# A four-image state-space, attention and expert kernel: two of three running sums by accumulating DMAs, one half product on VectorE, and other banks for the first image's rows

**Profiler page.** How to read it: one execution, slowest core, us unless ns; L and a number is a source line. 1 busy time by engine, 2 the same in 40 slices (tenths; PEclk the granted TensorE clock), 3 DMA queues, 4 the chain that set the end, 5 groups by cost and what they waited for, 6 DMA issues and landing times.

```text
span 4461.8 us, 26460 instructions
## 1 busy us (share of the span) xinstructions
PE 3525.3 (79%) x8961; PEld 1635.8 (37%) x9068; DVE 3294.7 (74%) x2096; ACT 2019.8 (45%) x2086; POOL 3082.3 (69%) x1423
## 2 busy tenths in 40 slices
PE   5656555557799998476898989376999997889999
PEld 2222222225334333244443433154343433644444
DVE  6898888889788888989788888898788886210000
ACT  2434244344465656453565656344566554211111
POOL 3787677789788988788789988798799885000000
PEclk8777777778799999778899999687999998989999
DMA  2111111101122233201232332111232231012222
GB/s 81 48 47 43 43 42 53 48 34 59 64 95 94 95 101 104 65 34 59 72 102 93 103 101 95 53 34 55 90 109 95 101 102 65 22 36 78 71 77 71
DMA packets 79295, 316.23 MB, mean 71 GB/s; under 512 B 9116, under 2 KB 16172, under 8 KB 79160
## 3 DMA queue, kind: packets, MB, share of 16 engines
q1 hardware_dynamic: 79160, 314.53, 20.9%
HBM read 306.57 MB, written 7.93 MB: 70 GB/s over the span
## 4 chain that ended last, share of the span: by engine, by line
PE 35%; DVE 28%; POOL 14%; ACT 12%; issue 10%; another core or an unknown queue 0%; DMA 0%; POOLq 0%; SPq 0%; DVEq 0%; ACTq 0%
DVE h L927 16%; PE ps L1428 12%; PE ps L1446 10%; POOL acc L513 7%; POOL h L497 7%; DVE dbu L912 5%; ACT ps L603 4%; PE ps L1176 3%; PE ps L1295 3%; ACT L603 2%; ACT hid L722 2%; DVE dtu L903 1%; ACT L722 1%; PE ps L1218 1%; PE ps L1355 1%
## 5 line engine op out<-in xcount | busy, mean ns | idle before, releaser
L497 POOL TENSOR_TENSOR h<-h,cbc 128x1024 f32<-128x1024 f32 (+1 forms) x768 | 1577.6, 2057 | 542.0 <-DVE h L927 538.3
L927 DVE TENSOR_TENSOR_SCAN h<-ps,dbu 128x1024 f32<-128x1024 f32 x768 | 1755.9, 2286 | 168.4 <-ACT ps L603 140.4
L513 POOL TENSOR_TENSOR acc<-acc,h 128x1024 f32<-128x1024 f32 x620 | 1471.6, 2386 | 123.7 <-DVE h L938 63.1
L603 ACT ACTIVATE ps<-dt,ch 128x1024 f32<-128x1024 f32 x768 | 858.9, 1118 | 1505.7 <-DVE h L927 1503.7
L1446 PE MATMUL ps<-hid,ring 128*128 128x512 f32 x2304 | 1077.3, 610 | 7.6 <-ACT gvar L565 5.4
L1428 PE MATMUL ps<-xln,ring 128*128 128x512 f32 x2304 | 1055.9, 604 | 34.3 <-ACT dt L593 23.7
L912 DVE TENSOR_TENSOR dbu<-dtu,ps 128x1536 f32<-128x1536 f32 (+2 forms) x576 | 898.8, 1560 | 206.6 <-PE ps L1261 174.6
L1428 PEld LDWEIGHTS ps<-xln,ring 128*128 128x128 f32 x2304 | 445.4, 194 | 566.6 <-issue 526.1
L1446 PEld LDWEIGHTS ps<-hid,ring 128*128 128x128 f32 x2304 | 445.7, 195 | 537.2 <-issue 506.0
L722 ACT ACTIVATE hid<-ps,b_sb 128x512 f32<-128x512 f32 x384 | 256.8, 686 | 455.4 <-PE ps L1428 453.7
L1261 PE MATMUL ps<-bcs,sel 128*128 128x512 bf16 (+2 forms) x496 | 191.9, 387 | 328.3 <-DVE dbu L912 225.9
(11 more groups left out here) (129 smaller groups left out, 2240.0 us busy)
## 6 DMA issues: line engine op xcount, KB each, us to landing
ring<-in_wpk SPq DMA_DIRECT2D x192, 768.0 KB, 4.2
cbc<-c_rows SPq DMA_DIRECT2D x256, 512.0 KB, 3.7
spare<-in_x SPq DMA_DIRECT2D x7, 1536.0 KB, 7.9
out<-x SPq DMA_DIRECT2D x4, 1536.0 KB, 6.2
ring<-qk_rows SPq DMA_DIRECT2D x4, 576.0 KB, 6.0
ring<-in_wqkv SPq DMA_DIRECT2D x4, 576.0 KB, 7.0
tmp<-in_gmat SPq DMA_DIRECT2D x4, 448.0 KB, 3.5
u<-in_x SPq DMA_DIRECT2D x1, 1536.0 KB, 7.9
```

The lines of the kernel that those rows point to most:

```text
L497: pool.tensor_tensor(h[:, j, first:], h[:, j, first:], cbc[:, n % 2, first:], ALU.mult).then_inc(hc_done, 1)
L513: pool.tensor_tensor(acc[:, j, :], so_far[:, j, :], h[:, j, :], ALU.add).then_inc(acc_done, count)
L603: act.activation(banks(DA, 2), dt[:, k % 2, j, :], ACT.Exp, scale=nega[:, j, n + k * N:n + k * N + 1]).then_inc(da_done, 1)
L927: dve.tensor_tensor_scan(rev(h[:, j, :], k), rev(banks(DA, 2), k), rev(dbu[:, n % 2, j, :], k), 0.0, ALU.mult, ALU.add).then_inc(scan_done, 1)
```

**Timings so far.**

| what | value |
|---|---|
| time, median of 3 | 4465.66 us |
| time of the profiled execution, and its span | 4463.97 us, 4461.8 us |
| PE busy | 3525.3 us (79%) |
| DVE busy | 3294.7 us (74%) |
| POOL busy | 3082.3 us (69%) |
| ACT busy | 2019.8 us (45%) |
| mean granted TensorE clock | 0.875 |
| load of one C row, 512 KB, from issue to landing | 3.7 us (median of 256) |
| load of one pair of expert weights, 768 KB | 4.2 us (median of 192) |

**Reference program.**

```python
# x: (4, 384, 32, 32) f32; K = 4 scan directions, N = 16 states, L = 1024 positions
def step(h, inp):                                   # selective scan of one image
    dtt, ut, bt, ct = inp
    dA = jnp.exp(dtt[..., None] * A)
    h = h * dA + (dtt * ut)[..., None] * bt[:, :, None, :]
    y = jnp.einsum('bkdn,bkn->bkd', h, ct)          # sum over the 16 states
    return (h, y)
...
x = x + _L0_conv_ref(_gn(x), ...)                   # group norm, 4 scans, layer norm, gelu
t = _to_tokens(x)
t = t + _L1_attn_ref(_ln_t(t), Wq, Wk, Wv)          # 1024 tokens, causal, one head of 384
t = t + _L1_ffn_ref(_ln_t(t), ...)                  # 4 experts, top 2, hidden 1536
```

**Modification.** In images 1 to 3 the sums of tiles 1 and 2 are accumulating DMAs from `h` into `acc`, issued by GpSimd, in every slot but the first of an image and the first two of direction 2 (`TURN`), where the sum changes its layout or its start. Each of the two tiles has its own semaphore; the next scan of the tile waits for it. VectorE takes the half product of one tile only, in every slot in which it took one or two. In the first image the rows of the next direction use the eighth bank (PO), and the step sizes' second halves use RB; the order of ScalarE's and VectorE's work around them changes with it.

```diff
+        SUM_DMA = (1, 2)
...
-            return 2 if k * N + n >= SIDE else 1
+            return 1
...
+        def by_dma(b, k, n, j):
+
+            return b >= 1 and j in SUM_DMA and (k, n) != (0, 0) and not (k == TURN and n < 2)
...
-            def total(b, k, n, j, count):
+            def total(b, k, n, j):
...
                 pool.wait_ge(hc_done, (kk * N + n) * CT + (j + 1))
+                if by_dma(b, k, n, j):
+                    done, count = sums[previous(b, k, n) + (j,)]
+                    pool.wait_ge(done, count)
+                    pool.dma_start(acc[:, j, :], h[:, j, :], accum_op=ALU.add).then_inc(acc_dma[j], 16)
+                    return
...
                         product(b, k, n, 0)
                         product(b, k, n, 1)
-                        total(b, k, n, 0, 1)
-                        total(b, k, n, 1, 1)
+                        if by_dma(b, k, n, 1):
+                            total(b, k, n, 1)
+                            total(b, k, n, 0)
+                        else:
+                            total(b, k, n, 0)
+                            total(b, k, n, 1)
                         product(b, k, n, 2)
-                        total(b, k, n, 2, 1)
+                        total(b, k, n, 2)
...
-                act.activation(xd[:, part], banks(RB), ACT.Copy)
-                act.activation(bcs[:, k % 2, part], banks(RB), ACT.Copy).then_inc(split_step, 1)
+                rows = banks(PO if from_first(b, k) else RB)
+                act.activation(xd[:, part], rows, ACT.Copy)
+                act.activation(bcs[:, k % 2, part], rows, ACT.Copy).then_inc(split_step, 1)
...
+                    if n - DT_N in range(CT):
+                        step_sizes(*after, n - DT_N, 0, PO)
+                        step_sizes(*after, n - DT_N, 1, RB)
...
-                else:
-                    dve.wait_ge(acc_done, t + 1)
+                elif (b, k, n) != (0, 0, 0):
+                    done, count = sums[previous(b, k, n) + (CT - 1 if is_int(b, 1) and k == 0 and n == 0 else j,)]
+                    dve.wait_ge(done, count)
                 dve.tensor_tensor_scan(rev(h[:, j, :], k), rev(banks(DA, 2), k), rev(dbu[:, n % 2, j, :], k),
                                        0.0, ALU.mult, ALU.add).then_inc(scan_done, 1)
...
-                    mm = pe.matmul(banks(RB), xpw_sb[:, j, k, :],
+                    mm = pe.matmul(banks(PO if first else RB), xpw_sb[:, j, k, :],
                                    u[:, j, s * HALF:(s + 1) * HALF], start=(j == 0), stop=(j == CT - 1))
-                mm.then_inc(row_full, 1)
+                mm.then_inc(first_full if first else row_full, 1)
```

More of the change, by code:

```diff
@@ L140, in build @@
         row_free = sem("row_bank_free")
+        first_full = sem("first_image_rows_full")
+        first_free = sem("first_image_rows_split")
         c_store = sem("c_rows_stored")
@@ L154, in build @@
         acc_done = sem("acc_done")
+        acc_dma = [sem(f"acc_by_dma_{j}") for j in range(CT)]
         acc_pe = sem("acc_tensor")
@@ L273, in sums_use, with from_first, first_use @@
             return stat if is_int(b, 0) else x_use(b * K + (GN_K - K), SUM_N + stat)
+        def from_first(b, k):
+            return 0 < b * K + k <= K
+        def first_use(b, k, s):
+            return (b * K + k - 1) * NH + s
         def rows_at(b, k, n):
@@ L294, in count_first_uses @@
                     order.append(("b", k, n + 1, 0))
-                    if rows_at(0, k, n) is not None or sums_at(0, k, n) is not None:
+                    if sums_at(0, k, n) is not None:
                         order.append(("x", k, n))
@@ L303, in build, with count_sums, previous @@
         LATER_USES = len(first_uses) - K * USES
+        def by_dma(b, k, n, j):
+            return b >= 1 and j in SUM_DMA and (k, n) != (0, 0) and not (k == TURN and n < 2)
+        def count_sums():
+            counts, by_pool, by_queue = {}, 0, [0] * CT
+            for b in range(NB):
+                for k in range(K):
+                    for n in range(N):
+                        for j in range(CT):
+                            if b == 0 and j < SUM_PE:
+                                continue
+                            if by_dma(b, k, n, j):
+                                by_queue[j] += 16
+                                counts[b, k, n, j] = acc_dma[j], by_queue[j]
+                            else:
+                                by_pool += 1
+                                counts[b, k, n, j] = acc_done, by_pool
+            return counts
+        def previous(b, k, n):
+            if n:
+                return b, k, n - 1
+            return (b, k - 1, N - 1) if k else (b - 1, K - 1, N - 1)
+        sums = count_sums()
         def pieces(m, part):
@@ L387, in c_rows_store @@
             def c_rows_store(b, k):
-                sp.wait_ge(row_free, rows_use(b, k, NH - 1) + 2)
+                if from_first(b, k):
+                    sp.wait_ge(first_free, first_use(b, k, NH - 1) + 1)
+                else:
+                    sp.wait_ge(row_free, rows_use(b, k, NH - 1) + 2)
                 sp.dma_start(c_rows[k % 2], xd[N:BC, :]).then_inc(c_store, 16)
@@ L416, in image_loads @@
                 if k == GN_K and n == SUM_N - 2:
-                    sp.wait_ge(acc_done, (b * K + k) * (N * CT) + 3 * CT)
+                    sp.wait_ge(acc_done, sums[b, k, 1, CT - 1][1])
                     group_blocks()
@@ L506, in total @@
                 pool.wait_ge(hc_done, (kk * N + n) * CT + (j + 1))
+                if by_dma(b, k, n, j):
+                    done, count = sums[previous(b, k, n) + (j,)]
+                    pool.wait_ge(done, count)
+                    pool.dma_start(acc[:, j, :], h[:, j, :], accum_op=ALU.add).then_inc(acc_dma[j], 16)
+                    return
                 if k == TURN and n == 0:
+                    if j in SUM_DMA and b:
+                        done, count = sums[b, k - 1, N - 1, j]
+                        pool.wait_ge(done, count)
                     pool.tensor_tensor(tmp[:, j, :].rearrange("p (w h) -> p w h", h=HH), turned_rows(acc[:, j, :]),
-                                       h[:, j, :].rearrange("p (w h) -> p w h", h=HH), ALU.add).then_inc(acc_done, count)
+                                       h[:, j, :].rearrange("p (w h) -> p w h", h=HH), ALU.add).then_inc(acc_done, 1)
                     return
                 so_far = tmp if k == TURN and n == 1 else acc
-                pool.tensor_tensor(acc[:, j, :], so_far[:, j, :], h[:, j, :], ALU.add).then_inc(acc_done, count)
+                pool.tensor_tensor(acc[:, j, :], so_far[:, j, :], h[:, j, :], ALU.add).then_inc(acc_done, 1)
             for k in range(K):
@@ L521, in _ @@
                         pool.wait_ge(acc_out, 2 * SUM_PE)
-                    total(0, k, n, SUM_PE, CT)
+                    total(0, k, n, SUM_PE)
             def image(b):
@@ L575, in copy_rows @@
                     act.wait_ge(c_store, kk * 16)
-                act.wait_ge(row_full, rows_use(b, k, s) + 1)
-                act.activation(xd[:, part], banks(RB), ACT.Copy)
-                act.activation(bcs[:, k % 2, part], banks(RB), ACT.Copy).then_inc(split_step, 1)
+                if from_first(b, k):
+                    act.wait_ge(first_full, first_use(b, k, s) + 1)
+                else:
+                    act.wait_ge(row_full, rows_use(b, k, s) + 1)
+                rows = banks(PO if from_first(b, k) else RB)
+                act.activation(xd[:, part], rows, ACT.Copy)
+                act.activation(bcs[:, k % 2, part], rows, ACT.Copy).then_inc(split_step, 1)
             def split_middle(b, k):
-                act.wait_ge(row_free, rows_use(b, k, NH - 1) + 2)
+                if from_first(b, k):
+                    act.wait_ge(first_free, first_use(b, k, NH - 1) + 1)
+                else:
+                    act.wait_ge(row_free, rows_use(b, k, NH - 1) + 2)
                 act.activation(bcs[MID:, k % 2, :], rest[MID:, :], ACT.Copy).then_inc(split_step, 1)
@@ L629, in first_window @@
                     return
+                if is_int(b, 0):
+                    if rows_at(b, k, n) is not None:
+                        copy_rows(*after, rows_at(b, k, n))
+                    if n - DT_N in range(CT):
+                        step_sizes(*after, n - DT_N, 0, PO)
+                        step_sizes(*after, n - DT_N, 1, RB)
+                    return
                 if n == DT_N:
@@ L633, in first_window @@
                     split_last(*after)
-                if n - DT_N in range(CT) and is_int(b, 0):
-                    step_sizes(*after, n - DT_N, 0, PO)
             def second_window(b, k, n):
                 after = following(b, k)
-                if rows_at(b, k, n) is not None:
+                if rows_at(b, k, n) is not None and not is_int(b, 0):
                     copy_rows(*after, rows_at(b, k, n))
@@ L649, in second_window @@
                     return
```

(45 more changed lines are left out.)

**Effect.** The edit cost 1.8% of the run time.

The changed kernel takes 4548.42 us (median of 4 runs, 4545.71 to 4552.55) against 4465.85 us: slower, with a ratio of 1.0185 (95% interval 1.0168 to 1.0203). The profiled span grew from 4461.8 to 4543.9 us, by 82.1 us.

The account below looks back on a forecast made before the run. Beside attention VectorE alone was taken to bound; beside the experts the order of TensorE (nearest), VectorE and GpSimd. 4466 - 45 (half product) - 12 (first image) + 4 (layer norm waits) = about 4413 us, range 4345 to 4495.

Parts of the forecast that it names:

- The step that failed: Beside the experts: 14.7 - 2.3 = 12.4 us between scans of a tile mostly fits product, sum, issue and landing.
- a chain of 11 to 12 us: After a tile's scan: product 2.4, at most one sum ahead 2.4, issue 1, landing 5 to 6 us.
- A landing of 5 to 6 us: Accumulating DMA, images 1 to 3: a plain copy of that size lands in 3.7 us, estimated 5 to 6 with the addition.
- The half product taken off VectorE: Some 32 slots an image, 96 in all: 1.22 us product becomes about 0.65, 55 us, counted as 35 to 50.
- GpSimd's relief alone: GpSimd falls from 12.7 to about 11 us a slot; scans waited for its sums only 1.8 us in 500.
- The first image, forecast about 12 us: VectorE waits 43.9 us of 500 for the spread row; another bank should end about 10 to 15 us.
- The strongest way to the other side: Accumulating DMA takes 9 us instead of 6, or issue holds GpSimd 3: about 0.5 us over 188 slots, near 4550 us.

**Why the prediction was wrong.**

The forecast was faster, 4413 us in a range of 4345 to 4495; the measured time is 4548.4 us, 82.6 us slower than before. **The main cause: the third scan of a slot (that of tile 2) waits for the accumulating DMA of the slot before, which must read the same buffer first.** With tile 1's sum alone as a DMA the kernel takes 4447.2 us; adding tile 2's makes it 4548.4 us, 101 us more. With the same DMAs and a second buffer for tile 2's state beside the experts, so that from slot 21 on its scan waits only for the DMA of two slots before, it takes 4455.8 us.

- **The step that failed: the prediction set 12.4 us from the end of a scan to the next scan of its tile against a chain of 11 to 12 us and concluded that this mostly fits.** The chain was sized rightly. In the changed kernel, in slots 20 to 63, tile 2's product ends on average 4.2 us after its scan, issue follows about 0.3 us later, and the DMA has landed 11.4 us after the end of the scan. What was wrong was to hold this against an average slot. The scan starts of the kernel before give, from the end of a third scan to the start of the next third scan (slots 21 to 63), a mean of 11.9 us but a median of 11.1: long slots, with an expert's output or a direction's rows in them, raise the mean, and a short slot gets nothing from them. Of the 129 intervals 70 were shorter than 11.4 us. Added up, what these lack of 11.4 us is 94 us, an estimate from the trace of the kernel before alone; the mean would have given none. In the changed kernel slots 20 to 63 take 98 us more than before.
- **A landing of 5 to 6 us, estimated from a plain load's 3.7 us: near, but it differs by tile.** Tile 1's DMA lands after 4.6 us, tile 2's after 6.5. The difference is the company: the product of tile 2 that lets its DMA go also lets the 512 KB load of a C row go. With that load held until the DMA had landed, tile 2's DMAs took 4.6 us and the kernel 4465.1 us, 83 us less. The Trainium skill, "DMA: Bandwidth & Descriptors", section "SWDGE vs HWDGE vs iDMA", says that the DMAs of GpSimd and those of the hardware generators feed different queues of the same engines, which serve them in turn. The traces agree so far as each transfer slows the other: the C row's load takes 4.3 us beside these DMAs and 3.7 us when it follows them. In what order the engines serve the two, no run shows.
- **The half product taken off VectorE in about 32 slots an image, counted as 35 to 50 us gained: wrong in sign where it was measured.** The number of slots was about right (103 in the trace of the kernel before, 96 counted). With this change alone, and no DMA, the kernel is 27.6 us slower than with the first image's part alone (4451.0 against 4423.4 us). VectorE's busy time fell by 43 us, but the scans' waits for a sum of GpSimd rose from 12.8 to 59.2 us and those for ScalarE's decay from 146.9 to 171.4 us. A full product of tile 1 on GpSimd takes 2.4 us where the half took 1.3, and the sums and tile 2's product stand behind it. The prediction judged the time of an engine by its total in a slot and not by what waits at the point where the work goes. With tile 1's sum off GpSimd as well, the kernel is still 23.8 us above the 4423.4. No run had both DMAs beside two half products, so what the half is worth there is not shown.
- **GpSimd's relief alone brings little: right, but only alone.** Tile 1's DMA took 260 us of busy time off GpSimd and made the kernel without tile 2's DMA 3.8 us faster. Beside tile 2's DMA it is worth 47.8 us (4596.3 us without it, 4548.4 with it), since tile 2's product then ends 4.2 us after its scan and not 5.0, and the landing is what the next scan waits for.
- **The first image, forecast about 12 us: right in kind, mis-sized.** It gained 41.9 us in a run of its own. In the scan starts, the slots of the two row halves gave 27 us over the four directions, and slots 8 to 10 gave 18 us, which were not counted: there the two halves of a step size had shared one bank, and TensorE had waited 41.8 us of 500 for ScalarE to read it, with the B row's spreading behind. ScalarE's table loads fell from 48 to 24 there too; what of the gain is theirs was not measured.
- **The strongest way to the other side** was a DMA of 9 us or an issue of 3 us, for 4550 us. The time came out so, and a scan that waits for a landing is the right kind of cause, but not for that reason: the issue took 0.88 us and tile 2's landing 6.5 us. The chain needed no such slowness to fail; that the figure of 4550 us fits is luck.

One path through the kernels, each step the difference of two measured times: 4465.2 us before; -41.9 for the first image's banks; +27.6 for the half product; -3.8 for tile 1's DMA; +101.2 for tile 2's: 4548.4 us. The steps depend on their order: taken before tile 1's, tile 2's DMA costs 145.3 us (4451.0 to 4596.3) and tile 1's then gives back 47.8. What the runs do not settle is which of the waits of the half product is worth how much; no run took GpSimd's and ScalarE's part of it asunder.

**What to carry to other kernels.**

When a sum or a copy that frees a buffer is moved to a DMA, the landing joins the chain from one use of the buffer to the next: hold it against the single intervals between two uses, read from the trace, and add up what the short ones lack; the mean hides them. Move the tile whose buffer has slack (here tile 1), or give the tile a second buffer, and look at what else the same event sets going on the DMA engines. And an engine that gains busy time gains nothing if the work goes to the engine whose result it waits for next.

**What the runs showed of the hardware.**

- An accumulating DMA of 512 KB within SBUF, issued by GpSimd, lands 4.5 us after issue (median) where no C row's load is let go with it; a plain load of 512 KB in the kernel before took 3.7 us. The fit for a DMA issued by GpSimd in the Trainium skill, "DMA: Bandwidth & Descriptors", section "Anatomy of one DMA — SWDGE (gpsimd) path", is 2.0 us plus the bytes over 436 GB/s; an estimate by it is 3.2 us. The measured 4.5 us are more, and for this kind of DMA the measurement stands.
- On the DMA engines it costs more than its bytes: 191.91 MB took 22.2% of the 16 engines' span and 314.53 MB of plain transfers 21.5%, so a byte that is accumulated took (22.2 / 191.91) / (21.5 / 314.53) = 1.7 times as long. The plain transfers are of other sizes and do not run within SBUF, so how much of this is the addition is not shown.
- The issue holds GpSimd 0.88 us, and about 0.3 us pass between the product and the issue.
- The operation right behind an issue is recorded as longer, 2.65 us where the same form took 2.39 us on average before, but it is hardly slower: its record starts 0.27 us before the record of the issue ends. From the end of the issue to the end of the sum behind it 2.39 us pass (median); from the end of one sum to the end of the next, in the kernel before, 2.32 us. Overlapping records have to be read by their ends.
